# Two attention and expert layers: experts' rows by token and batch in DRAM, routers' steps later in the order

## The diff under test

In the first expert layer the logits of the last group, the exponential and the turn of the gate stand later in the orders of TensorE, ScalarE and DVE, and DVE's gate work is cut into a part before the exponential and a part behind it. In the second the two turns of the last rows stand half a step to a step later. The row of a result in `expert_rows` is now token times 16 plus batch instead of batch times 128 plus token, so that four batches of one token, 2 KB, lie together and are fetched as one piece.

```diff
                         if first(e) and k == 0:
                             ln.tensor(t, tr_ps, ident[:], NG - 1)
-                            for j in range(NG):
+                            for j in range(NG - 1):
                                 gate.tensor_logits(t, tr_ps[:, 0, :], xnT, ln.xnT_done, j)
+                        if first(e) and k == 1:
+                            gate.tensor_logits(t, tr_ps[:, 0, :], xnT, ln.xnT_done, NG - 1)
                         if k:
                             down(e, b, k - 1)
-                        if first(e) and k == 1:
+                        if first(e) and k == 2:
                             gate.tensor_turn(t, tr_ps[:, 1, :], ident[:])
...
                             rows.scalar(a, tr_ps, NG - 1)
+                        if first(e) and unit == 2 * KF - 1:
                             gate.scalar_exp(a)
-                        if first(e) and unit == 2 * KF + 1:
+                        if first(e) and unit == 3 * KF + 1:
                             gate.scalar_turned(a, tr_ps[:, 1, :])
...
-                def gate_weights():
+                def gate_scores():
...
+                def gate_weights():
                     v.wait_ge(gate.exped, 1)
...
                             rest_inner(e, k * KF + c)
+                            if first(e) and k == 1 and c == 1:
+                                gate_scores()
                         if first(e) and k == 0:
                             rows.vector(v, NG - 1)
+                        if first(e) and k == 1:
                             gate_weights()
...
-                ins = g.iota(self.pay[:, i, :, D].bitcast(I32), [[T, NB]], base=i * TOK, channel_multiplier=1)
+                ins = g.iota(self.pay[:, i, :, D].bitcast(I32), [[1, NB]], base=i * TOK, channel_multiplier=NB)
...
-            at = i * TOK + k * GT
-            eng.dma_start(picked[:, k, i, :, :], mixed[at:at + GT].rearrange("(n t) d -> t n d", t=T)
-                          ).then_inc(picked_in[k], 16)
+            pick = mixed[i * TOK:i * TOK + TOK].rearrange("(t n) d -> t n d", n=NB)
+            eng.dma_start(picked[:, k, i, :, :], pick[:, GB * k:GB * k + GB, :]).then_inc(picked_in[k], 16)
...
                 def route_step(i, late):     # TensorE, and the same for ScalarE's scalar_turned
-                    if (i, late) == (0, 1):
+                    if (i, late) == (1, 0):
                         route.tensor_turn(t, route_ps, last, 0, GB)
-                    if (i, late) == (1, 0):
+                    if (i, late) == (1, 1):
                         t.wait_ge(route.xnT_done, last + 1)
                         route.tensor_turn(t, route_ps, last, GB, 2 * GB)
```

## What the kernel has to compute

```python
x = x + _L0_xattn_ref(_layernorm(x), ctx_1024, ...)   # 16 heads, softmax over heads
x = x + _L0_ffn_ref(_layernorm(x), ...)               # 8 experts, 2 kept per token
x = x + _L1_xattn_ref(_layernorm(x), ctx_1024, mask, ...)
x = x + _L1_ffn_ref(_layernorm(x), ...)               # 8 experts, 2 kept per token

def _L0_ffn_ref(x, W1, b1, W2, b2, Wr, br):
    logits = xf @ Wr + br
    topv, _ = lax.top_k(logits, 2)
    weights = softmax(where(logits >= topv[:, 1:2], logits, -inf))
    h = gelu(einsum('td,edh->eth', xf, W1) + b1[:, None, :])
    expert_out = einsum('eth,ehd->etd', h, W2) + b2[:, None, :]
    return einsum('etd,te->td', expert_out, weights)

def _L1_ffn_ref(x, Wr, Wg, Wu, Wd):
    scores = softmax(xt @ Wr.T)
    k_scores, k_ids = lax.top_k(scores, 2)
    k_w = k_scores / (k_scores.sum(-1) + eps)
    h = relu(einsum('td,efd->etf', xt, Wg)) * einsum('td,efd->etf', xt, Wu)
    out_e = einsum('etf,edf->etd', h, Wd)
    return sum over the two picks of k_w * out_e
```

## The kernel as it stood

| | |
|---|---|
| time, median of 3 | 780.54 us |
| the profiled execution's own time | 785.01 us |
| its span | 783.2 us |
| mean granted TensorE clock | 0.929 |
| PE, DVE, ACT, POOL busy | 84%, 68%, 62%, 42% |
| gate row loads (`b_gate_rows<-gate_rows`), issue to landing, median of 8 | 14.8 us |
| result tiles scattered (`expert_rows<-d_y,qk`) | 39, 974 ns each on POOL |

### One profiled run, no edit

One profiled execution on the slowest core, in us unless ns is written; L12 is line 12 of the kernel. 1 busy time (PEld: TensorE's weight loads), 2 busy tenths in 40 slices (PEclk: granted clock), 3 DMA queues, 4 the chain that ended last, 5 costly groups with the idle time before them and its releaser, 6 DMA issues. The chain is left out here.

```text
span 783.2 us, 15890 instructions
## 1 busy us (share of the span) xinstructions
PE 655.6 (84%) x5159; PEld 506.3 (65%) x5159; DVE 529.1 (68%) x1116; ACT 482.3 (62%) x1180; POOL 329.9 (42%) x330
## 2 busy tenths in 40 slices
PE   4477887669999999997797988888888699799990
PEld 2355666458788887885675777776767456566660
DVE  8777898875779789976555677877878443133332
ACT  3456676557788878883554788777687534244440
POOL 4357877860306023300141545476485414423332
PEclk9858899869999999999999899999999999899995
DMA  4696555111999995203000111130210101111106
GB/s 128 141 246 152 115 114 106 21 57 47 228 168 173 174 166 89 55 1 93 1 0 1 50 51 45 51 104 19 82 41 12 39 22 49 52 37 37 40 23 162
DMA packets 121597, 62.52 MB, mean 80 GB/s; under 512 B 66083, under 2 KB 109990, under 8 KB 121393
## 3 DMA queue, kind: packets, MB, share of 16 engines
q1 hardware_dynamic: 95856, 45.71, 25.6%
q10 hardware_dynamic: 23392, 11.60, 9.8%
q0 software_dynamic: 2272, 4.24, 1.6%
HBM read 41.11 MB, written 19.83 MB: 78 GB/s over the span
## 5 line engine op out<-in xcount | busy, mean ns | idle before, releaser
L1023 DVE TENSOR_TENSOR b_in_lo<-b_inner,b_in_hi 128x512 fp32r<-128x512 f32 x128 | 99.1, 812 | 36.1 <-ACT b_in_hi L952 35.9
L964 ACT ACTIVATE b_inner<-b_up,b_b_now 128x512 f32<-128x512 f32 x128 | 87.4, 686 | 29.6 <-PE b_up L677 28.1
L1683 POOL TENSOR_TENSOR f_prob<-f_expd,f_rtotal 128x512 f32<-128x512 f32 x64 | 66.6, 1041 | 75.8 <-DVE f_rtotal L1894 73.3
L1826 ACT ACTIVATE f_expd<-f_s,f_negmax 128x128 f32<-128x128 f32 x256 | 90.6, 378 | 11.7 <-DVE f_negmax L1886 11.7
L557 POOL TENSOR_TENSOR a_prob<-a_expd,a_rtotal 128x1024 f32<-128x1024 f32 x32 | 76.0, 2374 | 35.4 <-DVE a_rtotal L489 19.9
L952 ACT ACTIVATE b_in_hi<-b_inner 128x512 fp32r<-128x512 f32 x128 | 79.8, 632 | 0.0
L2058 POOL DMA_INDIRECT expert_rows<-d_y,qk x39 | 38.0, 974 | 88.9 <-DVE d_y L2201 78.9
L2194 DVE TENSOR_TENSOR d_inner<-d_relu,d_u 128x512 f32<-128x512 f32 x39 | 26.8, 688 | 65.4 <-PE d_u L2086 64.0
L668 POOL TENSOR_TENSOR b_w_hi<-b_w,b_zeros 128x512 fp32r<-128x512 f32 x14 | 21.6, 1542 | 109.7 <-DMA b_w<-in_W_dram 64.1
L1734 PE MATMUL f_t<-ident,f_prob 128*128 128x128 f32 x256 | 42.5, 290 | 23.5 <-POOL f_prob L1683 22.6
L1826 ACT ACTIVATION_READ_ACCUMULATOR f_expd<-f_s,f_negmax 128x1 f32 x256 | 56.1, 219 | 0.0
(11 more groups left out here) (280 smaller groups left out, 1694.6 us busy)
## 6 DMA issues: line engine op xcount, KB each, us to landing
routed_rows<-b_empty ACTq DMA_DIRECT2D x1, 8385.0 KB, 94.8
b_gate_rows<-gate_rows SPq DMA_DIRECT2D x8, 1024.0 KB, 14.8
kn<-k_parts SPq DMA_DIRECT2D x16, 288.0 KB
qn<-q_parts SPq DMA_DIRECT2D x16, 288.0 KB
b_w<-in_W_dram SPq DMA_DIRECT2D x14, 256.0 KB, 16.2
qk<-routed_rows SPq DMA_DIRECT2D x39, 65.0 KB, 1.8
qk<-in_Wg_dram SPq DMA_DIRECT2D x8, 256.0 KB, 2.8
qk<-in_Wu_dram SPq DMA_DIRECT2D x8, 256.0 KB, 3.0
```

Source lines behind the costliest of these rows:

```text
L964: a.activation(inner[:, k % 2, c, :], up_ps[:, c, :], ACT.Gelu, bias=b1_now[:, b, c:c + 1]).then_inc(innered, 1)
L1023: v.tensor_tensor(in_lo[:, k % 2, c, :], inner[:, k % 2, c, :], in_hi[:, k % 2, c, :].bitcast(F32), ALU.subtract).then_inc(in_lo_done, 1)
L1683: g.tensor_tensor(prob[:, q % 2, :, :], expd[:, q, :, :], rtotal[:, q, :].unsqueeze(2).broadcast_to([P, HQ, T]), ALU.mult).then_inc(probed, 1)
L1826: ins = a.activation(expd[:, q, j, :], s_ps[:, q, j, :], ACT.Exp, bias=negmax[:, q, j:j + 1], accum_out=total[:, q, j:j + 1])
```

## Forecast, written ahead of the run

The prediction took TensorE as the bound in both expert layers, and a transfer with the additions behind it at the end. It summed 2.5 + 1.2 + 1.3 = 5.0 us, from 780.54 to 775.5 us, range 771.5 to 778.8 us.

## Measured

Run time went down by 0.50%.

The changed kernel takes 776.91 us (median of 20 runs, 772.26 to 779.61) beside 780.59 us for the kernel before (20 runs, 776.95 to 784.84). The ratio is 0.9950, 95% interval 0.9935 to 0.9966: about 3.9 us faster. Timed again later, beside the experiments, it took 774.03 us against 779.89 us: ratio 0.9922 (0.9894 to 0.9949).

The account below looks back on a forecast made before the run.

Parts of the forecast that it names:

- 2.5 us in the first expert layer: First expert layer: net gain of 2.5 us, after 1.5 us taken off for DVE waiting on gate rows.
- the 1.5 us taken off for late gate rows: First expert layer: gate rows leave no sooner but are read some 5 us earlier; DVE, then TensorE, waits 1.5 us.
- to fill a wait: First expert layer: last logits behind the next up projections fill TensorE's 2.39 us wait for ScalarE's copy; 2 us counted.
- the 2 us I counted for it: First expert layer: work filling the pause saves about 2 us of the half clock's cost, 2.4 us.
- That the first down projections meet late remainders: First expert layer: first down projections meet DVE's remainders, coming only near 175 us; some gain returns as a wait.
- the feared stop of 8 us: Strongest way to slower: late gate rows stop TensorE 8 us in the second expert, 783 us; chance of slower 0.04.
- The second layer's turns: Second expert layer: next tile's up projections fill TensorE's 1.25 us wait; part returns at the fifth turn; 1.2 us gain.
- The fetch in 2 KB pieces: End: 2 KB pieces bring the first two groups 1 to 1.5 us sooner; 1.3 us taken.

## Looking back

### Why the prediction was right in sum, wrong in two steps and mis-sized in two

Forecast was 775.5 us (771.5 to 778.8) from 780.54 us; measured were 776.91 us beside 780.59 us, ratio 0.9950 (0.9935 to 0.9966), and in a second group of runs 774.03 us beside 779.89 us, 0.9922 (0.9894 to 0.9949). The forecast sum was 2.5 us in the first expert layer, 1.2 us in the second and 1.3 us at the end. By the stages of the traces it is 2.8, 0.6 and 0.7 us, 4.1 us together, between the two measured differences of 3.7 and 5.9 us. That the 2.5 us came so near is in part luck: the 1.5 us taken off for late gate rows were lost to something else.

**The main cause is the pause in TensorE ahead of the second group's up projections, together with the half clock behind it.** I expected the last logits, placed behind those projections, to fill a wait. Before, TensorE stood 2.39 us for ScalarE's copy of the last turned blocks, and from 174 to 180 us the granted clock was 0.52, near 1.2 of its 2.4 GHz. With the last logits behind those projections the pause is gone in every trace. The first expert layer, from its first up projection to its last addition, takes 194.7 to 195.8 us in the six traces that have the pause and 192.0 to 192.9 us in the four that haven't. Restoring the pause alone in the full change brought back a pause of 1.65 us, a granted clock of 0.55 for 6 us behind it and the old length, 195.8 us.

The times say the same, less sharply. Timed together, the full change took 774.03 us (ratio 0.9922), the change without its first-layer part 778.24 us (0.9975, interval 0.9948 to 1.0003) and the first-layer part with a wait that restores the pause 778.00 us (0.9980, 0.9952 to 1.0008). In the other group the first-layer part alone ran at 0.9961 (0.9940 to 0.9983). Single runs of one kernel spread over 5 to 10 us, so an estimate from all 199 timed runs is of use: a least-squares fit, with one base for each of the three groups and one term for each part (the kernel with only the last logits moved counts as one without the pause), gives 2.5 us for the absent pause (standard error 0.4), 1.1 us for the second layer's turns (0.5) and 0.7 us for the layout (0.5). One time seems to speak against this: the full change with its pause restored still ran at 0.9958 (0.9939 to 0.9978). Its trace shows where that comes from, a second expert layer of 140.9 us where it was 143.7 us before.

**That work in the pause keeps the clock up: mostly so, but the 2 us I counted for it are not shown.** In the profile after, the clock is 1.00 from 167 to 187 us. In a second trace of the same kernel it was 0.66 from 169 to 174 us, behind 24 matmuls of only eight columns and with no pause at all, and full after that. The Trainium skill's page "TensorE: Matmul & The Clock Gate", section "What's actually happening", says that the throttled state is the default and activity releases it; the traces agree in part, with 0.55 behind a pause and 1.00 where work fills it, but also 0.66 where no pause came before. The same section calls the number of slow matmuls variable from run to run; by that rule, too, the traces agree, with 1.00 and 0.66 in one kernel. The end of the layer hardly moved between those two traces (192.8 and 192.5 us). At the first reading of the gate rows the one with the low clock was 1.3 us behind (39.7 us after the first up projection, against 38.5 us), but it waited only 0.4 us for DVE's remainders in the whole layer, the one with the full clock 2.5 us. So a half-clock stretch without a pause cost this layer next to nothing. How the 2.9 us of pause and half clock together divide between the two isn't shown, since no kernel had the pause at a full clock.

**That the first down projections meet late remainders: wrong.** I had them wait until near 175 us, when the last of them was made before. They ran from 170.62 us without a wait, since the four remainders were made from 166.37 to 172.09 us and each was there in time for its own matmul. The wait turned up one group later, 0.8 us behind the exponential and its two table loads on ScalarE, and again in later experts, up to 0.7 us at a time.

**That the gate rows come late and cost 1.5 us: wrong, though the second load was in time by only half a microsecond.** I took the median landing time of all eight loads, 14.8 us, for the first of them, and expected DVE to wait for it and TensorE behind DVE. The first load lands sooner, 8.0 us after its issue in the trace before and 8.4 us in the one after. So the loads landed at 197.1 and 203.9 us and were read at 198.05 and 204.41 us, and no trace shows an engine waiting for them; nor did the feared stop of 8 us there come. The gain in the trace was 4.3 us at that first reading (42.8 us after the first up projection before, 38.5 us after) and 2.8 us at the layer's end. The 1.5 us between went in TensorE's waits for DVE's remainders in later experts, 1.7 us behind the first reading where there were none before, so DVE was the next limit in this layer. The 1.5 us that I took off were lost, but not where I put them.

**The second layer's turns: right mechanism, mis-sized, 0.6 us for 1.2 us.** I expected the next tile's up projections to fill TensorE's wait of 1.25 us for the normalised rows, and counted nearly all of it. It was filled. What came back is 0.25 us of waiting for ScalarE's copy before the fifth turn and 0.42 us ahead of the next turn of rows. With the turns moved alone the kernel ran at 0.9985 (0.9960 to 1.0009).

**What I left out: two half-clock stretches in the second layer, and their cause stays open.** The second layer's stage was 2.9 us shorter in the first trace after, and 2.3 us of this are not the turns' but shorter half-clock stretches. In three traces the stage took 140.8, 141.7 and 140.9 us: twice the full change, and once the full change with its pause restored. In the seven others it took 143.1 to 143.8 us, with the turns alone and with turns and layout together among them. So the shorter stretches were seen only where all three parts of the change are in. TensorE's waits in that stage don't explain it (9.5 to 9.7 us in all in those three traces, 9.8 to 10.3 us in the others), and three traces are few: it may be chance. With a term of its own in the fit these three kernels gain 1.5 us (standard error 0.8) beyond their parts, and the pause keeps 2.1 us (0.4), which doesn't settle it.

**The fetch in 2 KB pieces: right mechanism, mis-sized, 0.7 us for 1.3 us.** I expected larger pieces to bring the first two groups 1.3 us sooner. Of 3.6 us for one MB that asks for some 450 GB/s, an estimate from that sum, and no row stood behind such a rate. These are windows of the fetch before, at 512-byte pieces:

```profile
770.00:772.00 2.00, 0.00 (x0) 0.00 (x0) 0.00 (x0) 0.00 (x0) 0.00 (x0) 0.50 1.01 293
772.00:774.00 2.00, 0.00 (x0) 0.00 (x0) 0.00 (x0) 0.00 (x0) 1.35 (x2) 0.50 1.17 296
774.00:776.00 2.00, 0.00 (x0) 0.00 (x0) 1.65 (x2) 0.00 (x0) 1.17 (x1) 0.50 1.17 291
```

and after, at 2 KB:

```profile
760.50:762.50 2.00, 0.00 (x0) 0.00 (x0) 0.00 (x0) 0.00 (x0) 0.00 (x0) 0.50 1.00 321
762.50:764.50 2.00, 0.00 (x0) 0.00 (x0) 0.23 (x1) 0.00 (x0) 1.70 (x2) 0.50 0.96 308
764.50:766.50 2.00, 0.00 (x0) 0.00 (x0) 1.97 (x2) 0.00 (x0) 0.82 (x1) 0.50 0.98 368
```

The means are 293 and 332 GB/s, 13% more, and most of that comes in the last of the three windows, when DVE has begun its additions. The Trainium skill's page "DMA: Bandwidth & Descriptors", section "Specifications", puts the smallest transfer for line rate at 512 bytes. This trace differs: with the DMA engines all busy, 512-byte pieces moved 293 GB/s and 2 KB pieces up to 368. The layout alone ran at 0.9996 (0.9975 to 1.0017), which does not tell 0.7 us from none; that the addition comes sooner is shown by the traces only, 5.6 to 5.9 us behind the issue in five with the layout and 6.3 to 6.4 us in five without.

### What to carry to other kernels

A wait of TensorE in a dense stage can cost more than its length. Here pauses of 1.4 to 2.4 us, each with a half-clock stretch behind it, made the layer 2.9 us longer (195.4 against 192.6 us, means of six and four traces). Look for work further down the engine's own order that doesn't need the awaited data, and put it in front. When that moves a later link of a chain (here the gate rows) nearer to its reader, compare landing and reading times, since the margin here came down to 0.5 us. A faster transfer at the end of this kernel counted only up to DVE's first addition, since DVE was then busy almost without gaps. A kernel that puts one wait back should be read by the stages of its trace as well as by its time: here another stage differed by 2.9 us in the same trace.

### What the runs showed of the hardware that was not expected

The granted clock fell without any pause of TensorE, behind matmuls that move only eight columns each: 0.66 over 5 us in the second trace of the changed kernel, and 0.58 over 4 us with the last logits alone moved. In two other traces in which TensorE has the same order there (the first of the changed kernel, and the first layer's part alone) it stayed at 1.00.

Behind the wait of 1.55 us for the ranks in the second expert layer the clock was 0.66 over 5 us in the trace before, 1.00 in the first trace after and 0.66 in its second. With the pause of the first layer restored it was 1.00. These windows, each from 1.6 to 1.7 us behind the end of that wait, are before, after, after again and after with the pause restored:

```profile
643.50:648.50 5.00, 5.00 (x19) 3.36 (x18) 2.02 (x8) 1.47 (x3) 0.45 (x1) 0.66 0.11 28
```

```profile
636.50:641.50 5.00, 5.00 (x27) 3.28 (x26) 2.27 (x9) 2.07 (x4) 0.94 (x2) 1.00 0.11 30
```

```profile
636.60:641.60 5.00, 5.00 (x19) 3.37 (x18) 2.02 (x8) 1.47 (x3) 0.50 (x1) 0.66 0.10 28
```

```profile
638.80:643.80 5.00, 5.00 (x27) 3.25 (x26) 2.20 (x9) 2.07 (x4) 0.95 (x2) 1.00 0.10 30
```

In the same 5 us TensorE got through 19, 27, 19 and 27 matmuls or parts of them at equal busy time, so a trace's stage length must be read with its clock beside it before a change is given the credit.

Remainders on DVE that take 0.69 us in the median took up to 1.79 us where GpSimd was splitting weights at the same time. No run here takes GpSimd's work away, so that it is the cause is not shown (timeline after, first layer):

```profile
264.48 1.50 POOL L668 TENSOR_TENSOR b_w_hi<-b_w,b_zeros 128x512 fp32r<-128x512 f32 x1 [15.02 <-DMA b_w<-in_W_dram]
266.06 1.64 POOL L670 TENSOR_TENSOR b_w_lo<-b_w,b_w_hi 128x512 fp32r<-128x512 f32 x1
...
266.45 1.79 DVE L1028 TENSOR_TENSOR b_in_lo<-b_inner,b_in_hi 128x512 fp32r<-128x512 f32 x1
```
